# One-pass transposes at the start of the probability sums, and new places for the expert steps and the chunk work

## The diff under test

1. In the sum that makes a tile's transposed probabilities, the first product (E by the identity) is issued as a transpose (`is_transpose=True`) that still opens the accumulation; the second (WORK by minus the identity) stays a matmul. `pe.transpose` in the branch beside it is the same instruction with its own start and stop.
2. The tables that place the slots and the chunk work are new. Of the 48 slots, 41 instead of 40 stand among the attention pieces, and 7 instead of 8 behind the last step of the search. Projection, root, norm and router of the chunks move by up to two places, and VectorE's parts of them (`BESIDE`) stand at other places of its search.

```diff
 SLOTS = FT + 3
-SLOTS_IN = {7: (0, 0, 1, 0), 8: (2, 0, 1, 1), 9: (2, 0, 1, 1), 10: (2, 1, 1, 1), 11: (1, 0, 0, 3), 12: (2, 2, 1, 1),
-            13: (2, 1, 1, 1), 14: (1, 2, 0, 4), 15: (1, 1, 0, 2)}
-SLOTS_LATE = (2, 2, 0, 1, 3, 0, 0, 0)
+SLOTS_IN = {7: (0, 0, 0, 2), 8: (1, 1, 1, 1), 9: (1, 0, 0, 0), 10: (1, 1, 2, 1), 11: (1, 1, 1, 3), 12: (1, 2, 2, 1), 13: (1, 4, 0, 1), 14: (1, 0, 1, 4), 15: (2, 2, 0, 1)}
+SLOTS_LATE = (2, 0, 1, 1, 0, 1, 0, 2)
...
-CHUNK_WORK = {(5, 3): ("project", 0), (6, 1): ("root", 0), (6, 3): ("norm", 0), (7, 0): ("router", 0),
-              (9, 1): ("project", 1), (9, 3): ("root", 1), (10, 3): ("norm", 1), (11, 1): ("router", 1),
-              (13, 1): ("project", 2), (13, 3): ("root", 2), (14, 0): ("norm", 2), (14, 1): ("router", 2)}
-
-BESIDE = {1: ((4, "inputs", 0),), 6: ((22, "norm", 0), (31, "scale", 0)), 7: ((12, "logits", 0), (14, "route", 0)), 9: ((17, "norm", 1),),
-          10: ((25, "scale", 1),), 11: ((5, "logits", 1), (16, "route", 1), (28, "finish", 0)),
-          13: ((29, "norm", 2),), 14: ((6, "scale", 2), (11, "logits", 2), (15, "route", 2), (30, "finish", 1))}
+CHUNK_WORK = {(5, 2): ('project', 0), (6, 0): ('root', 0), (6, 3): ('norm', 0), (7, 0): ('router', 0), (9, 1): ('project', 1), (9, 3): ('root', 1), (10, 1): ('norm', 1), (10, 3): ('router', 1), (13, 1): ('project', 2), (13, 2): ('root', 2), (14, 0): ('norm', 2), (14, 1): ('router', 2)}
+
+BESIDE = {1: ((4, 'inputs', 0),), 6: ((22, 'norm', 0),), 7: ((4, 'scale', 0), (19, 'logits', 0), (30, 'route', 0)), 9: ((29, 'norm', 1),), 10: ((8, 'scale', 1),), 11: ((0, 'logits', 1), (17, 'route', 1)), 12: ((9, 'finish', 0),), 14: ((0, 'norm', 2), (9, 'scale', 2), (13, 'logits', 2), (16, 'route', 2), (29, 'finish', 1))}
...
                     if whole:
                         ins = pe.transpose(pT[:, H % 2, block], E1[:, st % DEEP, k, block], ident[:, :])
                     else:
-                        pe.matmul(pT[:, H % 2, block], E1[:, st % DEEP, k, block], ident[:, :], start=c == 0, stop=False)
+                        pe.matmul(pT[:, H % 2, block], E1[:, st % DEEP, k, block], ident[:, :], start=c == 0, stop=False,
+                                  is_transpose=True)
```

## The computation

```python
scores = einsum('bhqd,bhkd->bhqk', q, k) / sqrt(8)        # 16 heads of 8, 512 tokens
scores = where(causal, -inf, scores)
vals, idx = top_k(scores, 32)
attn = softmax(scores kept at idx, -inf elsewhere)
x = x + ga * ((attn @ v) @ Wo.T + bo)
h = layernorm(x) * (1 + cb) + sb
s = softmax(h @ gate_w.T); idx = top_k(s + gate_b, 2)[1]; w = s at idx
y = sum over experts of w * (silu((h @ w1 + b1) * (h @ w3 + b3)) @ w2 + b2)
x = x + gb * (y + the shared expert)
```

## Baseline

| | before |
|---|---|
| median of 3 runs | 262.22 us (261.82 to 263.36) |
| the profiled execution's own time | 263.4 us |
| its span (slowest core; all cores 256.9 to 261.6) | 261.6 us |
| PE busy | 245.6 us (94%) |
| PEld busy | 213.4 us (82%) |
| DVE busy | 213.2 us (82%) |
| ACT busy | 165.4 us (63%) |
| POOL busy | 129.2 us (49%) |

### Its profile

One profiled execution on the slowest core, in us unless ns is written; L12 is line 12 of the kernel. 1 busy time (PEld: TensorE's weight loads), 2 busy tenths in 40 slices (PEclk: granted clock), 3 DMA queues, 4 the chain that ended last, 5 costly groups with the idle time before them and its releaser, 6 DMA issues. The chain is left out here.

```text
span 261.6 us, 5793 instructions; the slowest of 8 cores (256.9 to 261.6 us)
## 1 busy us (share of the span) xinstructions
PE 245.6 (94%) x1756; PEld 213.4 (82%) x1756; DVE 213.2 (82%) x867; ACT 165.4 (63%) x515; POOL 129.2 (49%) x257
## 2 busy tenths in 40 slices
PE   5998999898899899999999999999998999998896
PEld 4986888787788778888788787888996999996785
DVE  3489999999599993999999999996699998003583
ACT  2246877746867783787765978737647766552560
POOL 2522999913305493493802867724704747276000
PEclk9999999999999999999999999999999799999999
DMA  5780000000000000000000000000000000000000
GB/s 135 181 285 3 1 1 4 0 4 1 0 3 1 3 0 1 3 0 3 1 1 13 1 0 4 0 3 0 1 3 10 1 4 0 3 0 1 13 0 10
DMA packets 3636, 4.54 MB, mean 17 GB/s; under 512 B 643, under 2 KB 3213, under 8 KB 3606
## 3 DMA queue, kind: packets, MB, share of 16 engines
q1 hardware_dynamic: 3174, 3.87, 5.3%
q10 hardware_dynamic: 432, 0.31, 0.6%
HBM read 3.92 MB, written 0.26 MB: 16 GB/s over the span
## 5 line engine op out<-in xcount | busy, mean ns | idle before, releaser
L556 DVE MATCH_REPLACE8 WORK<-TOPV,WORK 128x48 f32<-128x48 f32 (+29 forms) x180 | 76.8, 434 | 0.0
L548 DVE MAX8 TOPV<-WORK 128x8 f32<-128x48 f32 (+29 forms) x180 | 71.1, 438 | 0.0
L1053 PE MATMUL pO<-VX,PT 128*128 128x128 f32 x320 | 47.8, 281 | 0.6
L475 POOL TENSOR_TENSOR fu<-fa,fc 128x128 f32<-128x128 f32 x39 | 17.8, 456 | 57.0 <-ACT fc L885 45.5
L1011 PE MATMUL pS<-KT,QB 128*128 128x128 f32 (+24 forms) x116 | 39.7, 424 | 5.5 <-ACT S L783 4.3
L1053 PEld LDWEIGHTS pO<-VX,PT 128*128 128x128 f32 x320 | 41.8, 196 | 1.7 <-ACT PT L818 1.6
L818 ACT ACTIVATE PT<-pT 128x128 f32<-128x128 f32 (+3 forms) x64 | 27.8, 435 | 20.9 <-PE pT L1041 20.4
L1029 PE MATMUL pT<-w_ident,E 128*128 128x128 f32 x244 | 38.5, 289 | 0.0
L1029 PEld LDWEIGHTS pT<-w_ident,E 128*128 128x128 f32 x244 | 31.0, 192 | 6.9 <-issue 5.2
L1041 PE MATMUL pT<-minus_ident,WORK 128*128 128x128 f32 x244 | 35.6, 277 | 0.0
L1041 PEld LDWEIGHTS pT<-minus_ident,WORK 128*128 128x128 f32 x244 | 31.2, 192 | 0.2
(11 more groups left out here) (172 smaller groups left out, 456.9 us busy)
## 6 DMA issues: line engine op xcount, KB each, us to landing
w_w<-in_w SPq DMA_DIRECT2D x3, 832.0 KB
w_wmod_cols<-in_wmod_cols ACTq DMA_DIRECT2D x2, 128.0 KB, 4.7
xres<-in_x SPq DMA_DIRECT2D x4, 64.0 KB, 2.7
out<-osum SPq DMA_DIRECT2D x4, 64.0 KB, 1.6
xin<-in_x SPq DMA_DIRECT2D x1, 192.0 KB, 4.5
w_wmod_rows<-in_wmod_rows SPq DMA_DIRECT2D x1, 128.0 KB
xin<-in_x SPq DMA_DIRECT2D x1, 64.0 KB, 2.5
w_ident<-in_ident SPq DMA_DIRECT2D x1, 64.0 KB, 4.5
```

Source lines behind the costliest of these rows:

```text
L548: dve.max(TOPV[:, slot, k, 8 * r:8 * r + 8], src[:, slot, k, 0:n]).then_inc(s["search"], 1)
L556: dve.match_replace(out=WORK[:, slot, k, 0:n], in_to_replace=TOPV[:, slot, k, 8 * r:8 * r + 8], in_values=src[:, slot, k, 0:n], imm_value= ...
L1053: ins = pe.matmul(pO[:, VW * k:VW * k + VW], PT[:, H % 2, P * c:P * c + P], VX[:, c, k % NG, :], start=c == 0, stop=c == blocks - 1)
```

## Measured

New time over old: 0.9559, so faster.

The changed kernel is faster: ratio to the kernel before 0.9559, 95% interval 0.9515 to 0.9604, which on 262.1 us is about 250.6 us. The median of its four timed runs was 254.26 us (251.33 to 255.66), because some executions ran longer with several cores at a lower granted clock; the ratio leaves those out. The profiled execution took 253.37 us. Its core 3 is the slowest, at a clock of 0.966; core 7, on the other die, ran at 0.998 in this execution as in that of before, so the two traces are compared there. Core 7's span went from 257.5 to 245.2 us, 12.3 us.

A forecast was written before the change was run, and what follows sets the result against it. TensorE was taken as nearly full from 20 to 235 us, with VectorE's search beside it full only in stretches. Savings of 6.6 + 1.4 + 1.0, 9 us off 262.2 us, gave 253.0 us, range 248.5 to 258.5 us.

The forecast's parts named there:

- The main mechanism: Opening product of the probability sums on TensorE: halving its passes frees some 14 us of TensorE.
- The price of a block: TensorE's opening product: each block issued as a transpose saves about 0.12 us, some 14 us over 122 blocks.
- The term behind the search: TensorE after VectorE's search: 1.4 us less for 12 blocks, 1.0 us less for one slot fewer there.
- the search term: VectorE's search, 20 to 220 us: half of its 13.2 us idle time comes back, 6.6 us.
- The reason given for the root: VectorE's 5.0 us wait for the norm's root, its largest: the new places move scale and root apart.
- The way to the other side: GpSimd meets third chunk's root before VectorE's norm, holds expert steps; VectorE's new waits cancel savings: 264 us; slower 0.03.
- The stretch of lower clock in that sentence: Part of the slower case: a stretch at a lower clock, with VectorE's new waits, ends the kernel at 264 us.

## Afterwards

### Why the prediction was nearly right, and where it was off

**The result.** 253.0 us was forecast, in 248.5 to 258.5; the ratio 0.9559 on 262.1 us makes 250.6 us. The gain was 11.5 us, 9 were forecast. The main mechanism was right, one term of the sum was too small, and the reason given for one wait was wrong.

**The main cause** is the halved opening product of the probability sums, and not the new places. With the transposes alone and every place as before the kernel took 252.8 us, ratio 0.9601; with the new places alone it took 261.5 us, ratio 0.9937; with both 0.9559, an interval that overlaps that of the transposes alone. TensorE works through one list in order and was nearly always full (190.8 us of the 199.2 between 20 us and the end of the search), so each chunk's projection, norm and router came late from it, and VectorE, which has these pieces at fixed places of its search, stood waiting 13.2 us. With 13.8 us less on TensorE they come in time: with the transposes alone these waits were 3.0 us.

**The price of a block was right.** Forecast: 0.12 us for each of 122 blocks, some 14 us of TensorE. Measured on a core at clock 0.998 in both traces: TensorE's busy time fell from 241.7 to 227.9 us, 13.8 us or 0.11 us a block. The Trainium skill (TensorE: Matmul & The Clock Gate, section Terms) gives the transpose mode as "4× faster for FP32". The trace does not show four: instructions go from 244 to 122 and four blocks from 1.06 to 0.60 us of matmuls, and the measurement decides.

**The term behind the search came out, though one of its counts was wrong.** Forecast: 1.4 us for 12 blocks and 1.0 us for the expert step moved ahead. The stretch went from 13.1 to 10.7 us, 2.4 us. But only eight blocks stood there, worth 0.9 us (their products took 1.95 us before and 1.04 after), so that the sum fits to the tenth is in part luck. With the new places and without the transposes VectorE's idle time there was 13.3 us: the step moved ahead bought nothing in it by itself.

**The step that failed is the search term.** Forecast: only half of VectorE's 13.2 idle us come back, 6.6, because each chunk still has a chain across four engines. Measured: 10.2 us of the idle time went, and the search ended 9.2 us earlier. The chain is still there; what made it long was mainly the wait for a turn in TensorE's list, which the runs show by what went away when only TensorE's list got shorter. The 0.7 us in the tail were not in the sum.

**The reason given for the root was wrong.** The prediction tied the wait of 5.0 us for the root to the places that move scale and root apart. With the transposes alone, and neither moved, that wait was zero during the search. In the kernel before, GpSimd came to the root late, since the expert steps ahead of it in its own list waited for TensorE's products. With the new places alone it fell to 1.2 us, but the waits that end on TensorE, for the projection and the logits, were 5.3 and 3.0 us. New chunk places among the old places of the expert steps, with the transposes, still had 4.4 us of it and took 257.4 us. So places are a fit to a certain speed of TensorE and to each other; by themselves they gained 0.6%.

**The way to the other side did not come.** It was that GpSimd meets the third chunk's root before VectorE has reached its norm, and holds expert steps behind it. On the core at clock 0.998 VectorE had its part ready at 169.0 us, and GpSimd came to the root at 171.15 us, without a wait. VectorE waited 0.2 us or less for anything during the search except 2.0 us for the maximum of the logits. The stretch of lower clock in that sentence did come.

**What was given back.** With the transposes TensorE is idle 0.86 and 0.36 us at 183 to 187 us, while it waits for the third chunk's routing weights and for their copy; the kernel before had only the second of these. 1 to 2.5 us behind them the granted clock fell to 0.50 on three of eight cores with the whole change, and on seven of eight with the transposes, the new places of the expert steps and the old places of the chunk work. In that run the core that did not fall took 243.0 us and the slowest that did 251.4 us at a mean clock of 0.966. Six idle products in the gap of the whole change left one of eight falling, later and for some 3 us; the time of the whole change with them (ratio 0.9517, interval 0.9481 to 0.9553) can't be told from that without (0.9515 to 0.9604). So the fall is shown, and most of it was gone with the gap filled, but on another chip than the transposes alone; what it is worth for the slowest core of the whole change is not settled. The kernel with the shortest core, 243.0 us, was not run with its gap filled, and could be the fastest of all. The Trainium skill (TensorE: Matmul & The Clock Gate, Part 1: The HAM clock gate) lists two states of that gate, 1.2 and 2.4 GHz; the trace agrees, with 1.00 or 0.50 in every stretch that holds no switch.

### What to carry to other kernels

When one engine runs a single ordered list and is full, waits elsewhere that name a third engine can still be its lateness: here a wait for GpSimd's root of 5.1 us vanished when TensorE got 13.8 us less to do. Of a bound taken from the other engine's idle time (13.2 us here) more can then be had than half; here 10.2 us. A redrawing of places is to be timed by itself: here no gain on top of the transposes can be told, and half of the new tables with half of the old lost 5 us. Look at the granted clock of each core afterwards, since a shorter list can open new gaps.

### What the runs showed of the hardware

- A transpose of float32 can open a PSUM sum that a plain matmul goes on with. It is one instruction a block: weight load 142 ns against two of 192 ns.
- The granted clock fell 1 to 2.5 us behind idle times as short as 0.86 and 0.36 us with one transpose between them, and not on every core that had them: core 3 fell and core 7 did not, in the same run of the whole change. Once down, it stayed at 0.50 for up to 17 us, though TensorE was busy throughout. What decides how long was not tried.
- The Trainium skill (TensorE: Matmul & The Clock Gate, Part 4: PE-mode transpose) says that the full clock does not engage for transposes. Core 7 kept 1.00 up to 220 us with 122 more of them; whether they make a fall likelier or longer was not tried. The new places alone, without them, also had four cores fall, near 200 us, for 4 to 5 us, and the kernel before had one, near 203 us.
